# Message passing on a graph in one launch: x by dst gathered in the edges' own order, a third sort, the dense pass moved to the end, update lists worked off in blocks of four columns

### What does this kernel compute?

```python
def reference(x, src, dst, edge_attr_16, edge_attr_32, edge_weight, ...):
    # messages from dst, summed by src
    h = relu(concat([x[dst], edge_attr_16]) @ W1 + b1) @ W2 + b2
    x = layernorm(x + segment_sum(h, src, n))
    # attention over the edges of one src, 4 heads
    a = softmax_by_src(leaky_relu(score(x[src], x[dst])))
    x = layernorm(x + mean_heads(segment_sum(a * (x @ w)[dst], src, n)) + bias)
    x = layernorm(x + segment_sum(x[dst] * edge_weight, src, n) @ weight)
    # messages from src, summed by dst; only the last of 5 layers counts
    m = segment_sum(relu(x[src] + edge_attr_32), dst, n)
    x = layernorm(x + relu(relu(((1 + eps) * x + m) @ Wa + ba) @ Wb + bb))
    return x
```

### Which lines change?

x by dst is fetched first, in the edges' own order, into the rows with the attributes, and comes into src order with them (rows of 81 instead of 50 numbers). A third sort gives each edge's place in src order. The dense pass moves out of the sorts to the last gather, 150 steps ahead of its first block and 57 ahead of each other one. The third update writes into a third part of the row table that the last gather reads, and the layer norm of the updated rows moves behind that gather; the row table is built before the first final. Both output passes stand behind the gather. The update list is worked off in blocks of four columns (seven before) as far as a counted length reaches.

```diff
-BG = 7
+BG = 4
...
-FILL = (0, 50, 5)
+FILL = (150, 57, 57, 57, 57, 57, 57)
...
         if L == 2:
             for b in range(NB):
+                step(b % 2, "to_row4", "to4", b)
+            for b in range(NB):
                 step(b % 2, "mlp", "last", 0, b)
                 step(b % 2, "final", "final", 0, b)
-        for b in range(NB):
-            step(b % 2, "ln_rows", "other", L, b)
-            if L == 2:
-                step(b % 2, "to_row4", "to4", b)
+        else:
+            for b in range(NB):
+                step(b % 2, "ln_rows", "other", L, b)
+    before["dense"] = [Count(*now[l]) for l in range(2)]
     for b in range(NB):
-        step(b % 2, "from_row4", "from4", b)
+        step(1, "from_row4", "from4", b)
     before["sums", 3] = before["back", 3] = Count(*now[1])
     for b in range(NB):
+        step(b % 2, "ln", "other", 2, b)
         step(b % 2, "mlp", "last", 1, b)
         step(b % 2, "final", "final", 1, b)
...
+            sp.wait_ge(nat_rows, 3)
+            for i in range(EG):
+                sp.wait_ge(ax[i], 16 * ER8)
+                sp.dma_start(attN.rearrange("(p r) w -> p (r w)", r=ER)[:, i * ER8 * ATT:(i + 1) * ER8 * ATT],
+                             nat_att[:, i * ER8 * ATT:(i + 1) * ER8 * ATT]).then_inc(attn_out, 16)
...
-                    if L == 2:
-                        edge_rows(b, read4)
-                    if L < 2 or b < 2:
+                if L < 2:
+                    sp.wait_ge(upd_n, L + 1)
+                    for b in range(NB):
                         load(b % 2, before["other", L, b], rows128(upd, b))
-                    if L == 2:
+                else:
+                    sp.wait_ge(act_n[(NB - 1) % 2], before["msg", 2, NB - 1].act + 1)
+                    for b in range(NB):
+                        if b:
...
-            pool.wait_ge(attn_out, 16)
+            pool.wait_ge(ids_in, 16)
+            for r in range(ER):
+                gather(nat_att[:, r * ATT + XD:r * ATT + XD + F], x, nat_dst, r, ax[r // ER8])
+
+            pool.wait_ge(attn_out, 16 * EG)
             pool.wait_ge(idx_rdy, 1)
             for b in range(NB):
                 if b >= 2:
                     pool.wait_ge(atts_out[b % 2], 16 * uses(b))
-                    pool.wait_ge(dcol, b - 1)
+                    pool.wait_ge(d_rows, b - 1)
                 for i, m in tiles(b):
                     gather(att_buf[b % 2][:, i * ATT:(i + 1) * ATT], attN, eI, m, ga[b % 2])
 
-            pool.wait_ge(dcol, NB + 1)
             for b in range(NB):
                 for i, m in tiles(b):
-                    gather(D[:, b * W + i * F:b * W + (i + 1) * F], x, dG, m, gx[1])
-            for b in range(NB):
-                for i, m in tiles(b):
-                    gather(T2[:, b * W + i * F:b * W + (i + 1) * F], x, sG, m, gx[0])
-
-            first = []
+                    gather(S[:, b * W + i * F:b * W + (i + 1) * F], x, sG, m, gx)
+
+            listed = []
 
             def updates(L):
 
-                pool.wait_ge(table_out, L + 1)
                 nb = C * NT // BG
+                to, at_ = (thirds, home3) if L == 2 else (upd, home)
                 if L == 0:
                     pool.wait_ge(idx_rdy, 3)
 
-                    for i in range(nb):
-                        first.append(pool.value_load(home[0:1, i * BG:i * BG + 1], min_val=0, max_val=65535))
+                    listed.append(pool.value_load(count[0:1, 0:1], min_val=0, max_val=ROWS))
+                pool.wait_ge(table_out, L + 1)
                 for i in range(nb + 2):
                     if i < nb:
-                        with pool.If(first[i] < ROWS):
+                        with pool.If(listed[0] > i * BG * P):
                             if i >= 4:
-                                pool.wait_ge(ss[i - 4], 16 * BG * (L + 1))
+                                pool.wait_ge(ss[L][i % 4], 16 * BG * (i // 4))
                             for m in range(BG):
-                                picked(G[i % 4][:, m * F:(m + 1) * F], table, frm, i * BG + m, gs[i])
+                                picked(G[i % 4][:, m * F:(m + 1) * F], table, frm, i * BG + m, gs[L][i % 4])
                     if i >= 2:
-                        with pool.If(first[i - 2] < ROWS):
-                            pool.wait_ge(gs[i - 2], 16 * BG * (L + 1))
+                        k = i - 2
+                        with pool.If(listed[0] > k * BG * P):
+                            pool.wait_ge(gs[L][k % 4], 16 * BG * (k // 4 + 1))
                             for m in range(BG):
-                                scatter(upd, home, (i - 2) * BG + m, G[(i - 2) % 4][:, m * F:(m + 1) * F], ss[i - 2])
+                                scatter(to, at_, k * BG + m, G[k % 4][:, m * F:(m + 1) * F], ss[L][k % 4])
                 for i in range(nb):
-                    with pool.If(first[i] < ROWS):
-                        pool.wait_ge(ss[i], 16 * BG * (L + 1))
+                    with pool.If(listed[0] > i * BG * P):
+                        pool.wait_ge(ss[L][i % 4], 16 * BG * (i // 4 + 1))
                 pool.sem_inc(upd_n, 1)
 
             for L in range(3):
@@ -591,17 +602,17 @@
                         scatter(out, index, m, t[:, b * W + i * F:b * W + (i + 1) * F], fin)
 
 
-            for l in range(DL):
-                pool.wait_ge(dst_[l], 16 * dense_blocks(l))
-            put(0, final_s, sU, range(EARLY))
             for b in range(2):
                 pool.wait_ge(r4_out[b], 16 * uses(NB + 1 - b))
             for b in range(NB):
                 if b >= 2:
-                    pool.wait_ge(act_n[b % 2], before["from4", b - 2].act + 2)
+                    pool.wait_ge(act_n[1], before["from4", b - 2].act + 1)
+                    pool.wait_ge(dve_n[1], before["from4", b - 2].dve + 1)
                 for i, m in tiles(b):
-                    gather(g4_buf[b % 2][:, i * ROW4:(i + 1) * ROW4], row4, jI, m, g4[b % 2])
-            put(0, final_s, sU, range(EARLY, NB))
+                    gather(g4_buf[b % 2][:, i * ROW5:(i + 1) * ROW5], row5, jI, m, g4[b % 2])
+            for l in range(DL):
+                pool.wait_ge(dst_[l], 16 * dense_blocks(l))
+            put(0, final_s, sU, range(NB))
             pool.wait_ge(fin, 16 * C * NT)
             put(1, D, dUI, range(NB))
...
-            for i, n in order:
-                dense(i, n)
-            for i in range(ND - DL, ND):
-                dense_store(i)
-
-            def turn_in(s, o):
-                for b in range(NB):
-                    act_rows_in(b % 2, before["turn", s, b], blk(o, b))
+            at = [0]
+
+            def dense_some(k):
+
+                if at[0] == 0:
+                    for l in range(2):
+                        wait_pe(l, before["dense"][l].pe)
+                    for i in range(DL):
+                        act.dma_start(dR[i], xrows(x, i)).then_inc(dld[i], 16)
+                for i, n in order[at[0]:at[0] + k]:
+                    dense(i, n)
+                at[0] += k
+
+            for b in range(NB):
+                act.wait_ge(ga[b % 2], 16 * C * KB * (uses(b) + 1))
+                act.dma_start(rows128(attS, b), att_buf[b % 2]).then_inc(atts_out[b % 2], 16)
+                nc.scalar.activation(blk(D, b).rearrange("p (m f) -> p m f", f=F),
+                                     att_buf[b % 2].rearrange("p (m w) -> p m w", w=ATT)[:, :, XD:XD + F], ACT.Copy).then_inc(d_rows, 1)
...
+                dense_some(FILL[b])
+                n = before["from4", b]
+                wait_pe(1, n.pe)
+                act.wait_ge(g4[b % 2], 16 * C * KB * (uses(b) + 1))
+                copy(1, HB[1].rearrange("p (m f) -> p m f", f=F), g4_buf[b % 2].rearrange("p (m w) -> p m w", w=ROW5)[:, :, 0:F])
                 for v, o in enumerate((T1, D)):
-                    wait_pe(l, n.pe + v + 1)
-                    copy(l, blk(o, b), ps[l][v][:, 0:W])
+                    wait_pe(1, n.pe + v + 1)
+                    copy(1, blk(o, b), ps[1][v][:, 0:W])
+            dense_some(len(order))
+            for i in range(ND - DL, ND):
+                dense_store(i)
...
+                dense_some(FILL[b])
+                n = before["from4", b]
+                begin(1, n)
+                pe.wait_ge(act_n[1], n.act + 1)
+                turn_tiles(1, 0, lambda k: HB[1][:, k * P:(k + 1) * P])
+                pe.wait_ge(dve_n[1], n.dve + 1)
+                turn_tiles(1, 1, lambda k: X3[1][:, k * P:(k + 1) * P])
+            dense_some(len(order))
...
+
+            at = [0]
...
-                dense_some(owed[0])
-                owed[0] = FILL[0] if turns[0] <= 14 else FILL[2]
                 dve.wait_ge(turned, turns[0])
...
                 link(v.tensor_tensor(b[:, :, 1, :], a[:, :, 0, :], a[:, :, 1, :], ALU.max))
-                if owed[0]:
-                    dense_some(1)
-                    owed[0] -= 1
...
+            low, neg, tmp, use = t0[:, 0:SC], t1[:, 0:SC], t2[:, 0:SC], t3[:, 0:SC]
```

(193 more changed lines are left out.)

179 lines of the change are left out of this document (83 added, 96 removed).

### What did one profiled run look like?

One profiled execution on the slowest core, in us unless ns is written; L12 is line 12 of the kernel. 1 busy time (PEld: TensorE's weight loads), 2 busy tenths in 40 slices (PEclk: granted clock), 3 DMA queues, 4 the chain that ended last, 5 costly groups with the idle time before them and its releaser, 6 DMA issues.

```text
span 2599.8 us, 13229 instructions
## 1 busy us (share of the span) xinstructions
PE 973.6 (37%) x3762; PEld 586.7 (23%) x3762; DVE 1136.8 (44%) x2057; ACT 514.8 (20%) x889; POOL 1551.8 (60%) x1489
## 2 busy tenths in 40 slices
PE   0126664543151774236375425565610000270000
PEld 0014432322131443123123113333400000140000
DVE  8778887877987335003547103622140000630000
ACT  1016764321020222111001203232300101020000
POOL 0077777777777754730003740477787777877777
PEclk9999997555565887768677857798865555595555
DMA  4214433121111211010001013202521111000000
GB/s 138 101 40 117 118 103 79 45 47 29 21 25 26 70 40 49 12 40 14 19 0 54 13 27 106 55 13 57 151 71 22 25 25 25 12 12 11 11 11 11
DMA packets 140286, 120.04 MB, mean 46 GB/s; under 512 B 30522, under 2 KB 122615, under 8 KB 139831
## 3 DMA queue, kind: packets, MB, share of 16 engines
q1 hardware_dynamic: 79054, 65.53, 8.4%
q0 software_dynamic: 47040, 27.92, 6.2%
q10 hardware_dynamic: 14112, 25.70, 3.0%
HBM read 68.25 MB, written 52.06 MB: 46 GB/s over the span
## 4 chain that ended last, share of the span: by engine, by line
POOL 42%; DVE 19%; issue 16%; PE 14%; DMA 4%; ACT 2%; POOLq 1%; SPq 0%; DVEq 0%; ACTq 0%
POOL out L530 16%; POOL big L520 15%; PE ps L808 9%; POOL edge_rows L525 6%; POOL upd L530 5%; DVE rest L1221 4%; DVE rest L1222 4%; PE ps L908 1%; DMA table<-rows 1%; DMA edge_rows<-attS 1%; PE ps L836 1%; DVE rest L1216 1%; DVE rest L1246 1%; DVE big L1515 1%; PE ps L820 1%
## 5 line engine op out<-in xcount | busy, mean ns | idle before, releaser
L525 POOL DMA_INDIRECT edge_rows<-table,from x147 | 161.6, 1100 | 482.0 <-SPq L465 388.6
L520 POOL DMA_INDIRECT big<-attN,from x196 | 233.6, 1192 | 192.2 <-DVEq L1316 131.1
L530 POOL DMA_INDIRECT out<-rest,src_end x196 | 227.1, 1159 | 64.9 <-issue 59.4
L520 POOL DMA_INDIRECT big<-in_x,src_id x196 | 198.0, 1010 | 62.7 <-issue 62.7
L520 POOL DMA_INDIRECT big<-in_x,dst_id x196 | 195.7, 998 | 66.0 <-issue 63.1
L530 POOL DMA_INDIRECT out<-big,dst_end x196 | 192.5, 982 | 66.1 <-issue 64.7
L520 POOL DMA_INDIRECT big<-row,src_row x196 | 194.4, 992 | 62.8 <-issue 62.8
L1484 DVE SCALAR_TENSOR_TENSOR big<-ps,cols,hid 128x896 f32<-128x896 f32 x42 | 48.3, 1151 | 410.8 <-ACT hid L637 410.8
L1515 DVE TENSOR_TENSOR_SCAN big<-not_start,big 128x896 f32<-128x896 uint8 (+1 forms) x29 | 58.3, 2012 | 276.4 <-ACT big L618 275.7
L530 POOL DMA_INDIRECT upd<-edge_rows,home x147 | 145.5, 990 | 44.8 <-issue 44.8
L820 PE MATMUL ps<-ident,hid 128*128 128x128 f32 (+1 forms) x147 | 29.9, 367 | 335.1 <-ACT res L618 306.6
(11 more groups left out here) (304 smaller groups left out, 2471.8 us busy)
## 6 DMA issues: line engine op xcount, KB each, us to landing
edge_rows<-attS SPq DMA_DIRECT2D x21, 700.0 KB
big<-in_x ACTq DMA_DIRECT2D x49, 256.0 KB, 2.9
out<-big ACTq DMA_DIRECT2D x49, 256.0 KB, 2.1
table<-rows SPq DMA_DIRECT2D x21, 448.0 KB, 3.0
rows<-upd SPq DMA_DIRECT2D x21, 448.0 KB, 4.0
row<-big SPq DMA_DIRECT2D x7, 896.0 KB, 5.1
attS<-big SPq DMA_DIRECT2D x7, 700.0 KB, 3.7
attN<-big SPq DMA_DIRECT2D x1, 4882.8 KB
```

The costliest lines, as they stand in the source:

```text
L520: nc.gpsimd.indirect_dma_start(out=o, out_offset=None, in_=t, in_offset=bass.IndirectOffsetOnAxis(ap=index[:, m:m + 1], axis=0)).then_inc( ...
L525: nc.gpsimd.indirect_dma_start(out=o, out_offset=None, in_=t, in_offset=bass.IndirectOffsetOnAxis(ap=index[:, m:m + 1], axis=0), bounds_ch ...
L530: nc.gpsimd.indirect_dma_start(out=t, out_offset=bass.IndirectOffsetOnAxis(ap=index[:, m:m + 1], axis=0), in_=i, in_offset=None, bounds_ch ...
```

### How long did it take before?

| | us |
|---|---|
| median of 3 runs | 2597.51 (2589.56 to 2601.56) |
| the profiled execution's own time | 2601.54 |
| its span | 2599.8 |
| VectorE (DVE) busy | 1136.8, 44% |
| GpSimd (POOL) busy | 1551.8, 60% |
| TensorE (PE) busy | 973.6, 37% |
| ScalarE (ACT) busy | 514.8, 20% |

### What did the forecast say?

GpSimd's chain of indirect transfers was taken to bound both ends: 2598 - 168 (front) - 26 (two updates) + 10 (wider edge rows) + 170 (tail) = about 2585 us. Forecast 2588 us, no change that counts, between 2480 and 2670.

### Did it help?

Run time went up by 4.3%.

The changed kernel takes 2709.85 us (median of 4 runs, 2694.32 to 2718.08) against 2595.94 us before (4 runs): the ratio is 1.0433, with a 95% interval of 1.0377 to 1.0488. The profiled execution took 2714.32 us, its span is 2712.6 us. The forecast was 2588 us, no change that counts, between 2480 and 2670.

The account below looks back on a forecast made before the run.

Parts of the forecast that it names:

- a gain of 194 us: Front and updates: 168 us from updates beginning earlier, 26 us from two shorter updates.
- a loss of 170 us in the tail: From the third update to the end: 1,115 us forecast against 945 before, as both output passes wait for the dense steps.
- Updates begin near 835 us: Front: x by dst starts at about 6 us beside the sorts, so updates begin near 835 instead of 1003, 168 us gained.
- Two shorter updates give 26 us, wider edge rows take 10: Updates: 49 columns become 44, some 13 us less in each of two that count; wider edge rows add 10 us.
- The third update is hidden: Tail: the third update, over 100 us before the dense steps start, gives no gain of its own.
- The dense pass starts 220 us after the third layer's table is ready: Tail: VectorE must first finish local norms, to4 (about 55 us), final(0) (73) and masks (28), 220 us in all.
- The dense pass takes 320 us, and seven gathered blocks that drain its pipeline 45: Tail: 490 dense steps at 0.65 us of VectorE each, 320 us, plus 45 for seven from4 blocks draining the pipeline.
- Two output passes take 530 us: End of the kernel: both put passes wait for the dense pass, then take 262 us for one, about 530 for two.
- a half clock: Dense pass: strongest way to a slower result, PE at half clock makes steps 0.85 us and the time 2680 us.
- the dense steps hidden there: Old place of the dense pass: the 490 dense steps were taken as hidden before the change.
- its account of the front: Kernel before: GpSimd waits 131 us for the sort, then three passes of about 290, 262 and 261 us; updates begin at 1003.

### Why was the prediction wrong?

The main cause of the outcome is the new place of the dense pass. In its old place, in the gaps of the first gather and of the sorts, it cost 67 us (2595.4 us with it, 2528.8 with the pass left out); in the new one, at the last gather, it cost 258 us (2709.9 and 2452.0). Everything else in the change is worth 77 us (2528.8 to 2452.0, both without the pass). 77 gained and 191 lost is the 114 us that the kernel became slower.

The prediction had this mechanism: it put the dense pass in front of both output passes and took most of the gain back for it. It forecast no change because it set a gain of 194 us (168 at the front, 26 in two updates) against a loss of 170 us in the tail (from the third update to the end) and 10 in wider rows. Three sizes failed, all to the same side. The step that failed most is the price of the dense pass in the tail: 365 us forecast, 443 measured.

- *Updates begin near 835 us.* They begin at 858 us, 23 later. The pass that fetches x by dst beside the sorts was set at 268 us, with 25 more for two transfers of 13 us such as the kernel before shows. Those two did not come, but the pass takes 320 us: 200 transfers at 1.60 us each, gaps included.
- *Two shorter updates give 26 us, wider edge rows take 10.* That was right, in the sum and in both parts. The two updates are 14.1 and 12.0 us shorter, and what lies between an update and the next is 3.2 and 6.9 us longer: 16 us won in all. (That the wider rows are what costs the 10 us, no run shows.) The third update is hidden, as forecast: after it the last gather still waits 25 us for the row table.
- *The dense pass starts 220 us after the third layer's table is ready.* It starts 247 us after it, counted from the third update's first transfer. The row table, set at 55 us, takes 82, from 1557 us to the first final at 1639; the other parts (63 us to the row table, 71 for the finals, which work out the last layer for the rows by src, and 31 for the masks, which mark where a node's edges begin and end) fit the forecast to 3 us. From its second block on, the table waits for a load of edge rows (1134 KB) each time: 9.4 us in the median there, where the stores of the row table and the third update's transfers run beside it, and 5.0 us in the message stage of the same layer. Which of the two slows it, no run shows.
- *The dense pass takes 320 us, and seven gathered blocks that drain its pipeline 45.* It takes 443 us, 78 more, in three parts of nearly the same size. First, the pace: the 0.65 us a step was taken from VectorE's busy time, but VectorE is busy for only 315 us of this stage. The pass is a chain over three engines, worked in three lanes, and unbroken it takes 7.03 us a block of ten steps, 344 us for 49 blocks: 24 more than 320. That pace stood in the trace of the kernel before, where the blocks around 212 us start 7.03 us apart. Second, the breaks: only six of the seven gathered blocks interrupt the pass, but each costs 9 to 14 us, 70 in all instead of 45, because after it the next one or two blocks run with TensorE at half clock (11.03 us at half clock throughout). Third, start and end, for which the prediction had nothing: 29 us, of which 8 are two more blocks at half clock at the start.
- *Two output passes take 530 us.* They take 528 us.

Added to the prediction's own sum, 2585 + 23 + 27 + 78 - 2 is 2711 us; the profiled span is 2712.6. The prediction had named a half clock, with 0.85 us a step, as the way to 2680 us, and yet ended its range at 2670. A block at half clock costs more than that, 1.10 us a step, but TensorE ran so only at the start and behind breaks; the mean granted clock of the stage was 0.83. With the pass in one piece ahead of the seventh gathered block the clock was 0.96 and the pass took 370 us, but the kernel took 2798.8 us (one run), since the pass then started only behind six gathered blocks. With equal portions of 70 steps ahead of the blocks, instead of 150 and then 57, the clock was 0.90 and the kernel took 2690 us.

What the prediction did not price is the old place. It called the dense steps hidden there, though it also said that they slow the joined list, and its account of the front (131 us of waiting, then passes of 290, 262 and 261 us) ends at 944 us and not at the 1003 that it gives. In the kernel before, GpSimd was through with its gathers at 953 us and then waited 49.5 us: the joined list was ready only at 849 us, the first layer's table, whose work starts behind the list, landed at 986 us, and reading the list's 28 block heads took until 1002. With the dense pass left out, the list was ready at 743 us, the gathers ended 27 us earlier, and the first update began at 928 us, 75 us earlier. The changed kernel begins it at 858 us with or without the dense pass in the tail. So of the 145 us won at the front, 75 come from taking the dense pass away, and only 70 from the rest of the change.

### What carries over to other kernels?

Work that "fills a gap" should be priced in the place to which it moves, by what waits for its end. Here the first scatter to the output waits for the dense pass, so a late start makes all of it, and both output passes behind it, part of the path. It should be priced in the place that it leaves, too: here it was not free there. Take the pace of a pipeline over several engines from the distance between two blocks in a steady stretch of the trace (7.03 us), not from the busy time of its busiest engine (5.9 us of VectorE a block): the rest is time in which the engines wait for one another. A with-and-without run of the moved part in both kernels gives the price of each place in four numbers.

### What did the runs show of the hardware?

In the dense pass of the changed kernel TensorE's granted clock fell at each of the six breaks or right behind it. At the first one, a gathered block at 1862 us, TensorE stood idle for 1.7 us ahead of the 14 transposes of the gathered block and for 2.6 us soon after them; then the 128x512 products took 2.07 us instead of 1.12, in keeping with the two levels of the clock (1.2 and 2.4 GHz), for one or two blocks. A break of this kind does not always cost a slow block: with equal portions, two of the six were followed by products of 1.13 us at once. The Trainium skill ("TensorE: Matmul & The Clock Gate", What's actually happening) says that the throttled clock is the default and that activity releases it. The trace of the tail agrees: in the last output pass, where TensorE runs nothing, the granted clock is 0.50; at the start of the dense pass it is 0.50 for two blocks, and then 1.00 until the first break (busy times of the changed kernel):

```profile
1741.00:1773.50 32.50, 18.66 (x52) 11.19 (x52) 18.16 (x28) 13.03 (x31) 0.00 (x0) 0.50 0.13 41
1773.50:1858.00 84.50, 56.93 (x289) 34.21 (x289) 70.96 (x108) 59.53 (x145) 0.00 (x0) 1.00 0.23 75
```

Early in a trace the granted clock is no guide: from 181 to 192 us of the kernel before it reads 1.00, while the 128x512 product at 180.77 us takes 2.07 us.

An indirect transfer is not a constant on GpSimd. A gather of rows of x took 0.94 us at its quickest in the pass by src (128 rows each). In the pass beside the sorts of VectorE (125 rows each) it took at least 1.2 us, 1.30 in the mean, and up to 1.93 us while VectorE scanned the masks (252 to 283 us of the changed kernel):

```profile
250.71 1.22 POOL L531 DMA_INDIRECT big<-in_x,big  x1 [0.30 <-issue]
252.24 1.64 POOL L531 DMA_INDIRECT big<-in_x,big  x1 [0.30 <-issue]
...
256.36 1.92 POOL L531 DMA_INDIRECT big<-in_x,big  x1 [0.31 <-issue]
```

That VectorE's sorts and scans hinder GpSimd there is read from the times alone; no run took them away. One run bears on it: in the kernel before, the pass of the attributes took 233.6 us of GpSimd's time beside the dense pass, and 208.8 us with the dense pass left out. Whether VectorE's work or the dense pass's loads and stores made the difference, it does not show.
